# Zero fill issued by the sync engine, row numbers beside the output products, statistics of two groups early, stored tiles awaited later

## What was changed

Four things move. The four transfers of zeros go from ScalarE's instruction stream to the sync engine's, behind the load of group 1's context. In the last group of attention 0, slot numbers and the tile table of group 0 are computed at steps 46 and 47 (before: 41 and 43; the output products begin at step 46). The layer norm statistics of groups 1 and 2 for feed-forward 0 are taken at steps 27 and 40 of that group, into buffers of their own, and those of group 3 between two other pieces of feed-forward 0. On GpSimd, the scatter of groups 1 to 3 goes ahead of the splitting of attention 1's weights, and the wait for all stored tiles goes from the end of feed-forward 0 to group 1's first gather, at step 2 of attention 1.

```diff
@@ -75,8 +75,8 @@
 ROWS0 = (6144, 16384)
 XRING, YRING = 6, 4
 TURN_B_SLOT, ADD0_SLOT, LN_SLOT = 5, 30, 38
-CLEAR_STEP = 8
-ROUTE0_LOGITS, ROUTE0_SHIFT, ROUTE0_EXP, ROUTE0_PARTS, ROUTE0_PLACES, ROUTE0_SLOTS = 29, 31, 33, [35, 36, 37], 39, [41, 43]
+STATS_STEPS = [27, 40]
+ROUTE0_LOGITS, ROUTE0_SHIFT, ROUTE0_EXP, ROUTE0_PARTS, ROUTE0_PLACES, ROUTE0_SLOTS = 29, 31, 33, [35, 36, 37], 39, [46, 47]
 GATHER_STEPS = {(0, 2 + 2 * j): 8 + j for j in range(8)} | {(0, 24 + 3 * j): 16 + j for j in range(8)} \
     | {(1, 24 + 3 * j): 24 + j for j in range(8)}
 ADD_STEPS = {(0, 18): 1, (0, 48): 2, (1, 48): 3}
@@ -272,6 +272,8 @@
     share = sb("share", [P, GROUPS * TILES, K0])
     tile_row, tile_expert = (sb(n, [P, sum(SETTILES0)], I32) for n in ("tile_row", "tile_expert"))
     zeros = sb("zeros", [P, 2 * D])
+    mean_more = sb("mean_more", [P, GROUPS - 1, TILES, 2])
+    rstd_more, vareps_more = sb("rstd_more", [P, GROUPS - 1, TILES]), sb("vareps_more", [P, GROUPS - 1, TILES])
     ntile, first_tile, ends = (sb(n, [P, E0]) for n in ("ntile", "first_tile", "ends"))
     square = sb("square", [P, E0, E0])
     tile_e, tile_x, tile_r = (sb(n, [P, max(SETTILES0)]) for n in ("tile_e", "tile_x", "tile_r"))
@@ -406,6 +408,15 @@
         return phase_sems[-1]
 
     PHASES = ("attn0", "ffn0", "attn1", "ffn1")
+    def moments_of(s, n):
+        return mean_more[:, n - 1, :, :] if s is sems["ffn0"] and n else meanvar[:, :, :]
+
+    def vareps_of(s, n):
+        return vareps_more[:, n - 1, :] if s is sems["ffn0"] and n else vareps[:, :]
+
+    def rstd_of(s, n):
+        return rstd_more[:, n - 1, :] if s is sems["ffn0"] and n else rstd[:, :]
+
     def rows_of(s, n):
         return xn_more[:, n - 1, :, :] if s is sems["ffn0"] and n else xn[:, :, :]
 
@@ -538,7 +549,14 @@
             sp.dma_start(dst, a[name]).then_inc(w_ffn0_in, 16)
         for dst, name in ((bq1[:, :], "bq1"), (bk1[:, :], "bk1"), (bv1[:, :], "bv1")):
             sp.dma_start(dst, a[name]).then_inc(bias1_in, 16)
-        for it in range(1, GROUPS):
+        load_ctx(att0, 1, len(att0.units))
+        sp.wait_ge(cleared, 4)
+        for i, n in enumerate(ROWS0):
+            for rows in (rows_in[i], rows_out[i]):
+                sp.dma_start(rows.rearrange("(p r w) d -> p r (w d)", p=P, w=2),
+                             zeros[:, :].unsqueeze(1).to_broadcast([P, n // (2 * P), 2 * D]))\
+                  .then_inc(sems["ffn0"].cleared, 16)
+        for it in range(2, GROUPS):
             load_ctx(att0, it, len(att0.units))
         for dst, name in ((wo1[:, :, :], "wo1"),
                           (wr1[:, :], "wr1")):
@@ -604,7 +622,12 @@
 
         def ln(s, n):
             pool.wait_ge(s.ln_var, FIRST + n + 1)
-            pool.tensor_tensor(rstd[:, :], vareps[:, :], minus_half[:, :], ALU.pow).then_inc(s.ln_rstd, 1)
+            pool.tensor_tensor(rstd_of(s, n), vareps_of(s, n), minus_half[:, :], ALU.pow).then_inc(s.ln_rstd, 1)
+
+        def stored_to(s, n):
+
+            for j in range(n - YRING, n):
+                pool.wait_ge(s.y_stored[j % YRING], 16 * (j // YRING + 1))
 
         def attention(att, nxt):
             s = att.s
@@ -624,6 +647,8 @@
                     ins.then_inc(s.normed, 1)
                 if step == LN_STATS:
                     ln(*ahead)
+                if ahead is not None and ahead[0] is sems["ffn0"] and step in STATS_STEPS:
+                    ln(ahead[0], STATS_STEPS.index(step) + 1)
                 stack(it, step, ahead)
                 if att is att1 and ahead is not None and ahead[0] is s:
                     if step == CTX_STEP:
@@ -696,16 +721,13 @@
         def gather(n):
 
             g, rest = divmod(n, TILES * K0)
+            if g == 1 and rest == 0:
+                stored_to(sems["ffn0"], NTILES0)
             if g >= 2 and rest == 0:
                 pool.wait_ge(sems["ffn0"].added, g - 1)
             pool.indirect_dma_start(
                 gathered[:, g % 2, rest, :], None, rows_out[int(g > 0)],
                 bass.IndirectOffsetOnAxis(ap=slot_i[:, n:n + 1], axis=0)).then_inc(sems["ffn0"].gathered[g], 16)
-
-        def stored_to(s, n):
-
-            for j in range(n - YRING, n):
-                pool.wait_ge(s.y_stored[j % YRING], 16 * (j // YRING + 1))
 
         def ffn0(nxt):
             s = sems["ffn0"]
@@ -720,22 +742,18 @@
                     pool.wait_ge(s.slots, 1)
                     for n in range(TILES * K0):
                         scatter(n)
-                        if n == 3:
-                            ln(s, 1)
-            ln(s, 2)
-            ln(s, 3)
+                    ln(s, 3)
+            pool.wait_ge(s.slots, 2)
+            for n in range(TILES * K0, GROUPS * TILES * K0):
+                scatter(n)
             pool.wait_ge(w_attn1_in, 16 * 4)
             for i in range(3):
                 split(att1.s, i, [(wqkv1[:, i, :], wqkv1_split[:, i, 0, :], wqkv1_split[:, i, 1, :])])
-            pool.wait_ge(s.slots, 2)
-            for n in range(TILES * K0, GROUPS * TILES * K0):
-                scatter(n)
             pool.wait_ge(att1.s.w_split, 3)
             stored_to(s, SETTILES0[0])
             for n in range(TILES * K0):
                 gather(n)
             ln(nxt, 0)
-            stored_to(s, NTILES0)
 
         def ffn1(nxt):
             pool.wait_ge(w_ffn1_in, 48)
@@ -1253,17 +1271,7 @@
                 act.activation(att.pt[:, n % PTBUF, 0:att.width], bank[TURN_BANK + n % 2][:, 0:att.width], ACT.Copy)\
                    .then_inc(s.turned_act, 1)
 
-            def clear_rows():
-                act.wait_ge(cleared, 4)
-                for i, n in enumerate(ROWS0):
-                    for rows in (rows_in[i], rows_out[i]):
-                        act.dma_start(rows.rearrange("(p r w) d -> p r (w d)", p=P, w=2),
-                                      zeros[:, :].unsqueeze(1).to_broadcast([P, n // (2 * P), 2 * D]))\
-                           .then_inc(sems["ffn0"].cleared, 16)
-
             def step_of(it, step, items, ahead):
-                if att is att0 and it == 0 and step == CLEAR_STEP:
-                    clear_rows()
                 if 0 <= step - att.lag < items:
                     turned_out(it, step - att.lag)
                 if step == LN_OUT:
@@ -1417,9 +1425,9 @@
             chain.link(ins)
             dve.memset(spare[:, 0:1], 0.0)
             for t in range(TILES):
-                ins = dve.bn_aggr(meanvar[:, t, :], stats[:, t, :])
+                ins = dve.bn_aggr(moments_of(s, n)[:, t, :], stats[:, t, :])
             chain.link(ins)
-            dve.tensor_scalar(vareps[:, :], meanvar[:, :, 1], EPS, None, ALU.add).then_inc(s.ln_var, 1)
+            dve.tensor_scalar(vareps_of(s, n), moments_of(s, n)[:, :, 1], EPS, None, ALU.add).then_inc(s.ln_var, 1)
 
         def ln_apply(s, grp, n, last, part=0, parts=1):
 
@@ -1427,7 +1435,8 @@
             if last is not None:
                 dve.wait_ge(last[0].ln_turned, FIRST + last[1] + 1)
             for t in range(part * TILES // parts, (part + 1) * TILES // parts):
-                dve.tensor_scalar(rows_of(s, n)[:, t, :], resid[:, grp * TILES + t, :], meanvar[:, t, 0:1], rstd[:, t:t + 1],
+                dve.tensor_scalar(rows_of(s, n)[:, t, :], resid[:, grp * TILES + t, :],
+                                  moments_of(s, n)[:, t, 0:1], rstd_of(s, n)[:, t:t + 1],
                                   ALU.subtract, ALU.mult).then_inc(s.ln_xn, 1)
 
         def split_x(s, n):
@@ -1608,6 +1617,9 @@
                         if (it, step - t) in ADD_STEPS:
                             add_routed(ADD_STEPS[it, step - t], [t])
                 if ahead is not None and ahead[0] is f0:
+                    if step in STATS_STEPS:
+                        n = STATS_STEPS.index(step) + 1
+                        ln_stats(f0, n, n)
                     if step == ROUTE0_SHIFT:
                         logits_out(0, 7)
                         shifted(0)
@@ -1830,16 +1842,14 @@
                 dve.tensor_copy(h_turned[:, i % 2, :, :].rearrange("p c t -> p (c t)"), bank[2 + i % 2][:, :])\
                    .then_inc(s.tile_hid, 1)
 
-            ln_stats(s, 1, 1)
             ln_apply(s, 1, 1, None)
+            ln_stats(s, 3, 3)
             split_x(s, 1)
-            ln_stats(s, 2, 2)
             ln_apply(s, 2, 2, None)
             logits_out(1, 6)
             add_shared(0)
+            ln_apply(s, 3, 3, None)
             split_x(s, 2)
-            ln_stats(s, 3, 3)
-            ln_apply(s, 3, 3, None)
             add_shared(1)
             logits_out(2, 6)
             split_x(s, 3)
```

## The program it belongs to

```python
x = x + tanh(g_xattn[0]) * xattn0(layernorm(x), ctx_1024, ctx_1024, mask)      # 16 heads of 8
x = x + tanh(g_ffn[0]) * ffn0(layernorm(x))
x = x + tanh(g_xattn[1]) * xattn1(layernorm(x), ctx_1024, ctx_1024, lens)      # 16 heads of 64, causal
x = x + tanh(g_ffn[1]) * ffn1(layernorm(x))                                    # 16 experts, 4 chosen

def ffn0(flat):                     # 8 experts, 2 chosen, hidden width 512
    shared_out = silu(flat @ w1_shared) @ w2_shared
    topk_w, topk_idx = top_k(softmax(flat @ w_router), 2)
    topk_w = topk_w / topk_w.sum(-1)
    # routed_out = sum over the two chosen experts e of
    #              topk_w * (silu(flat @ w1_routed[e]) @ w2_routed[e])
    return shared_out + routed_out
```

## Where the time went without the edit

| what | value |
|---|---|
| median of 3 runs | 1102.02 us (1099.6 to 1106.58) |
| the profiled execution | 1099.06 us, span 1097.3 us |
| TensorE matmul busy | 914.9 us (83%) |
| VectorE busy | 746.8 us (68%) |
| ScalarE busy | 538.7 us (49%) |
| GpSimd busy | 444.1 us (40%) |
| granted TensorE clock, mean | 0.923 of full speed |

### One profiled run, no edit

The page is one execution under the profiler, slowest core; times in us unless marked ns, Lnnn a source line. Parts: engine busy times, 40 slices in busy tenths (PEclk is TensorE's granted clock), DMA queues, the critical chain, the costliest instruction groups (busy, mean ns, idle before and its releaser), DMA issues.

```text
span 1097.3 us, 21212 instructions
## 1 busy us (share of the span) xinstructions
PE 914.9 (83%) x6648; PEld 710.3 (65%) x6648; DVE 746.8 (68%) x2735; ACT 538.7 (49%) x1576; POOL 444.1 (40%) x572
## 2 busy tenths in 40 slices
PE   4338888888678888978799898699788999999997
PEld 1224656565466778956576576476577888778886
DVE  2338888788776335448977968767775866858665
ACT  4358888786333334447566566465612223232221
POOL 3437878686471720037753754544715000000000
PEclk9668999897898999989899899899989999999999
DMA  7894001000020221100000002200000000000000
GB/s 261 305 386 176 11 1 33 1 2 1 10 92 28 90 63 54 48 12 26 8 11 13 10 12 95 112 1 2 2 1 1 1 11 1 1 10 1 11 1 10
DMA packets 47933, 52.57 MB, mean 48 GB/s; under 512 B 5072, under 2 KB 44496, under 8 KB 47056
## 3 DMA queue, kind: packets, MB, share of 16 engines
q1 hardware_dynamic: 23184, 23.95, 6.6%
q10 hardware_dynamic: 22592, 23.07, 5.9%
q0 software_dynamic: 2048, 4.20, 1.3%
HBM read 21.97 MB, written 29.23 MB: 47 GB/s over the span
## 4 chain that ended last, share of the span: by engine, by line
PE 61%; DVE 23%; issue 6%; ACT 3%; ACTq 3%; DMA 2%; POOL 1%; SPq 1%; DVEq 0%; POOLq 0%
PE bank L899 7%; PE bank L885 7%; PE bank L771 6%; PE bank L772 5%; PE bank L773 5%; PE bank L1139 5%; DVE p L1562 4%; PE bank L966 3%; PE bank L916 3%; PE bank L1144 3%; PE bank L1046 3%; ACTq L1260 3%; PE bank L838 3%; PE bank L924 2%; PE bank L1036 2%
## 5 line engine op out<-in xcount | busy, mean ns | idle before, releaser
L623 POOL TENSOR_TENSOR p<-p,rden 128x512 f32<-128x512 f32 (+2 forms) x384 | 256.6, 691 | 191.1 <-DVE rden L1554 190.3
L1243 ACT ACTIVATE p<-p,nmax 128x256 f32<-128x256 f32 (+1 forms) x512 | 241.0, 477 | 109.5 <-DVE nmax L1562 76.9
L1562 DVE CUSTOM_DVE_ANT_0 p<-bank,mask 128x256 f32<-128x256 f32 (+1 forms) x512 | 174.6, 379 | 4.6 <-issue 4.6
L899 PE MATMUL bank<-ident,p 128*128 128x128 f32 x896 | 150.5, 299 | 10.2 <-issue 5.3
L1377 ACT ACTIVATE silu<-bank 128x512 f32<-128x512 f32 x108 | 64.3, 599 | 182.6 <-PE bank L773 182.4
L899 PEld LDWEIGHTS bank<-ident,p 128*128 128x128 f32 x896 | 110.2, 151 | 44.3 <-issue 23.4
L1573 DVE COPY pt<-bank 128x512 f32<-128x512 f32 (+1 forms) x152 | 95.8, 631 | 10.8 <-PE bank L899 10.6
L1800 DVE SCALAR_TENSOR_TENSOR acc<-bank,combine,acc 128x128 f32<-128x128 f32 x256 | 72.1, 344 | 44.8 <-PE bank L1144 41.4
L607 POOL TENSOR_TENSOR rstd<-vareps,minus_half 128x4 f32<-128x4 f32 x16 | 16.5, 1028 | 210.8 <-DVE vareps L1422 210.7
L1243 ACT ACTIVATION_READ_ACCUMULATOR p<-p,nmax 128x1 f32 x512 | 99.7, 195 | 0.0
L771 PE MATMUL bank<-x_high,wup_split 128*128 128x512 f32 x216 | 90.8, 420 | 9.7 <-DVE hidden L1892 8.6
(11 more groups left out here) (243 smaller groups left out, 1881.6 us busy)
## 6 DMA issues: line engine op xcount, KB each, us to landing
rows_in<-zeros ACTq DMA_DIRECT2D x1, 8192.0 KB, 34.1
rows_out<-zeros ACTq DMA_DIRECT2D x1, 8192.0 KB, 48.8
w<-in_w SPq DMA_DIRECT2D x2, 2304.0 KB, 13.7
rows_in<-zeros ACTq DMA_DIRECT2D x1, 3072.0 KB, 10.0
rows_out<-zeros ACTq DMA_DIRECT2D x1, 3072.0 KB, 17.6
x_tile<-rows_in SPq DMA_DIRECT2D x46, 64.0 KB, 1.8
rows_out<-y_tile SPq DMA_DIRECT2D x46, 64.0 KB, 1.6
ctxT<-in_ctxT SPq DMA_DIRECT2D x8, 256.0 KB, 3.4
```

Source lines behind the costliest of these rows:

```text
L623: ins = pool.tensor_tensor(pn, pn, inv, ALU.mult)
L899: ins = pe.transpose(out[:, col:col + P], att.p[:, n % att.pbuf, lo + kt * P:lo + (kt + 1) * P], ident[:, :])
L1243: act.activation(pn, pn, ACT.Exp, bias=nmax[:, n % ITEMS, qt:qt + 1], scale=-1.0, accum_out=den[:, n % ITEMS, qt:qt + 1]).then_inc(s.exped, 1)
L1562: ins = dve.tensor_tensor_reduce(att.p[:, n % att.pbuf, lo:lo + wd], src[:, lo:lo + wd], mask, -1.0, -2 * NEG, ALU.add, ALU.min, accum_out ...
```

## A guess before measuring

Where the change acts first, the kernel was taken as bound by ScalarE's instruction stream, neither arithmetic nor memory. Terms 26 + 4 + 8 - 3 - 3 + 5 = 37 us gave 1065 us, 1053 to 1078 in 8 cases of 10.

## Timing with the edit

The changed kernel takes 1059.38 us (median of 4 runs, 1057.04 to 1061.46), against 1103.9 us of the kernel before beside it: a ratio of 0.96, with a 95% interval of 0.9559 to 0.964. Measured once more on another occasion it took 1059.46 us against 1099.38 us, a ratio of 0.9627 (0.9595 to 0.9659). The two profiled executions differ by less, 1097.3 and 1059.4 us of span, 37.9 us. Runs of one kernel spread over 4 to 12 us here, and mostly the ones with the lower mean granted clock of TensorE are the longer: of the runs of the kernel before on that other occasion, one at 0.931 took 1093.08 us, one at 0.917 took 1103.12 us, and one in a slow state, at 0.638, took 1325.26 us and is left out. A single trace is therefore read by stretches between fixed events, not by its span.

A forecast was written before the change was run, and what follows sets the result against it.

The forecast's parts named there:

- first term of the sum: First group of attention 0: ScalarE, idle 32.51 us behind its issues of zeros, is released; about 26 us gained.
- The other five: Row numbers 4 us, early statistics 8 us saved and 3 us lost, weight splitting 3 us lost, attention 1 start 5 us.
- the lead that the other engines had gained during the wait: First group of attention 0: engines had worked ahead while ScalarE waited; losing that lead costs 6.6 us of the gain.
- The way named for a slower kernel: Attention 0: zeros delay the second context and slow fetches, a 30 us wait later, 1110 us; slower by over 1%: chance 0.01.
- Row numbers beside the output products: End of attention 0: row numbers computed beside the output products fill VectorE's wait of 3.87 us; about 4 us gained.
- Statistics of two groups early: End of attention 0: about 3 us lost on VectorE; waits before row transposes go, with the third group about 8 us saved.
- Splitting attention 1's weights beside the tile loop: Tile loop: splitting beside it instead of ahead of it may slow VectorE's copies; 3 us lost.
- The later wait for stored tiles: Start of attention 1: TensorE's wait of 5.03 us for a context split held on GpSimd behind stored tiles goes; 5 us saved.

## Review

### Why the prediction was right, and which of its steps missed

The time was forecast at 1065 us (1053 to 1078), 37 us less, and came at 1059.4 us, 40 to 45 us less by the medians and 37.9 us by the traces. The main cause is that ScalarE no longer issues the zeros; this one part alone brought the kernel from 1096.85 to 1072.09 us. Only this first term of the sum (26 us) came as forecast. The other five were forecast at 11 us together and came at 11.6 us, but none of them alone: their misses cancel, and that the sum is so near is in this part luck.

**The main cause, ScalarE released from issuing the zeros (forecast 26 us): right.** Four transfers of 22 MB in sum, issued one after the other into one queue, held ScalarE for 32.5 us at step 8 of the first group. With them issued by the sync engine and nothing else changed, the kernel fell from 1096.85 to 1072.09 us, a ratio of 0.9769 (0.9723 to 0.9814), and the four groups of attention 0 ended 24.5 to 28.5 us earlier. The forecast took off 6.6 us for the lead that the other engines had gained during the wait; by these ends it is 4 to 8 us. That the issuer is held by the transfers ahead of it in the queue is shown too: with ScalarE still issuing the same bytes, but with a transfer at each of four steps far apart, each issue took 0.6 us and the time was the same 1072.06 us. The way named for a slower kernel, zeros that delay the second context or slow a busy attention, did not come about: at 385 GB/s beside busy engines attention 0 kept its pace, and the context load issued at 97.69 us was not late, as with the zeros on ScalarE's queue and the sync engine free it was issued at 96.70 us. The Trainium skill, DMA: Bandwidth & Descriptors, under "Issuing engines are not separate DMA queues", says that issuing from several engines only saves the time that the sequencer takes to initiate a transfer, which is usually small beside it. Here that time was 32.5 us on an engine of the critical path, and saving it was about two thirds of the gain.

**Row numbers beside the output products (forecast 4 us): missed, nothing.** The step that failed is that filling VectorE's wait of 3.87 us brings the rest nearer by as much. The wait did go, and the last group is 2.8 us shorter than with the row numbers put back ahead of the products (50.7 us against 53.5). But the numbers take VectorE about 9.5 us (259.31 to 268.78 us in the trace after) and the products 3.8, so TensorE then waits 6.69 us in front of the row transposes, with nothing to do from 265.7 to 272.4 us. Its granted clock is 0.50 (the 1.2 GHz level) from 272 to 276 us, and the transposes and the shared products take 1.09 and 5.54 us; with the numbers put back they took 0.63 and 3.74 us at a granted clock of 1.00. So the next stretch is 2.4 us longer and the gain is given back. The forecast had looked at VectorE's wait alone. In the kernel before, TensorE waited too, inside these products, for a copy that VectorE made only after the row numbers (timelines of VectorE and TensorE, kernel before):

```profile
292.35 0.41 DVE L1583 COPY ctx<-bank 128x256 f32<-128x256 f32 x1
292.82 3.78 PE L966 MATMUL bank<-wo,ctx 128*128 128x128 f32 x16 [5.11 <-DVE ctx L1583]
```

The move shifts this wait of TensorE, with the slow clock behind it, from the products to the transposes.

**Statistics of two groups early (forecast 8 us saved, 3 us lost at the end of attention 0): 7.9 us net, where 5 were forecast.** With the row numbers in their old place and the rest of the change in, the stretch from the update of group 2's rows to the first tile took 80.8 us, against 88.7 before. The two calculations lengthen the last group by about 1 us (53.5 us against 51.8 to 52.7 in the three traces without them), not 3, and the stretch behind it is 9.2 us shorter (27.3 us against 36.5). No run takes the early statistics alone, so this is the sum of all that the change moved in that stretch, the splitting below among it.

**Splitting attention 1's weights beside the tile loop (forecast 3 us lost): missed, no loss.** GpSimd's splits ran from 348 to 358 us, where VectorE only has operations that read TensorE's banks, and tiles 12 to 20 took 30.5 us, against 30.9 before. By the rows this move even took away a wait that the forecast had given to the statistics, the one in front of group 3's transposes. In the kernel before, the splits ran beside VectorE's normalising of that group (timelines of VectorE, GpSimd and TensorE, kernel before; the GpSimd row is the second of its six):

```profile
319.44 6.92 DVE L1430 TENSOR_SCALAR xn_more<-resid,meanvar,rstd 128x128 f32<-128x128 f32 x4 [1.12 <-POOL rstd L607]
320.47 2.40 POOL L686 TENSOR_TENSOR wqkv_split<-wqkv,wqkv_split 128x1024 fp32r<-128x1024 f32 x1
326.50 0.63 PE L765 MATMUL bank<-ident,xn_more 128*128 128x128 f32 x4 [2.56 <-DVE xn_more L1430]
```

Four operations that take 1.11 us elsewhere took 6.92 us, and TensorE waited 2.56 us for them; in the changed kernel they took 2.86 us and TensorE waited for nothing. How much of the 9.2 us is this and how much the statistics is not shown.

**The later wait for stored tiles (forecast 5 us saved): mis-sized twice.** At the start of attention 1 it saves 7.3 us and not 5, as the wait for the second split (0.79 us) goes as well and the products run at the faster clock level (0.40 us each at a granted clock of 1.00, where they took 0.63 at 0.50). But the forecast had no term for what GpSimd does once released: it splits the context of attention 1 at once, in the same microseconds in which VectorE normalises rows for attention 1, and the four operations take 4.74 us instead of 1.12, 3.6 us lost in the tile loop. With the wait put back they took 1.11 us; with the wait moved as in the change and the splits held until VectorE was done, the loss was gone, the gain at the start of attention 1 stayed, and the kernel took 1052.1 us, 9.9 us less than with the wait put back, which was measured beside it; 7.2 us of this are the start of attention 1. The Trainium skill, SBUF — State Buffer, section "Who interferes with whom", says that a `tensor_scalar` on VectorE can enter a mode that needs the ports it shares with GpSimd, and that whichever starts first has them for the whole instruction. The trace agrees: GpSimd's four instructions took 1.03 to 1.26 us back to back, as long as with VectorE done (1.04 to 1.28 us), and VectorE's four end with the last of them.

So the terms are 27.3 (the earlier end of group 2 in the trace after) + 0 + 7.9 + 0 + 7.3 - 3.6 = 38.9 us by the stretches. Tiles 15 to 33 took 42.5 us before, 44.3 in the first trace after and 41.9 in a second trace of the same kernel; such a difference is in the 37.9 us of the first pair. Why the medians differ by 44.5 us in the first measurement and by 39.9 us in the second is not settled; two runs of the kernel before at mean granted clocks of 0.931 and 0.917 differ by 10 us, more than this.

### What to carry to other kernels

Look for an idle stretch of a compute engine that ends "<-issue" while that engine's own queue has long issue rows: large transfers behind each other in one queue hold the engine that issues them until those ahead have nearly all moved. Give them to an engine that has nothing to compute, or space them; either brought the same 25 us here. Before a wait of an engine is taken away, ask what it will do at the new time and whom that blocks, and before work is moved beside other work, compare the two lengths and look for the next engine that waits for it: work of 9.5 us does not vanish behind products of 3.8 us, and here it left TensorE idle and then at half its clock.

### What the hardware showed that was not expected

- An issue behind other large transfers came back when nearly all of them had moved, however large it was itself. In the kernel before, the four issues took 0.63, 4.91, 7.90 and 20.85 us. Estimated from the GB/s of the trace (217 from 33 to 36 us, then 385 to 388), about 2 MB had moved when the second issue came back, 5 MB at the third and 13 MB at the fourth. So of the transfers ahead some 1 to 2 MB were left each time, while the bytes outstanding with its own were 4, 10 and 10 MB. Into a queue that had drained, a transfer of 8192 KB was issued in 0.56 us. Why it is so stays open.
- GpSimd can make VectorE's small operations take several times as long without any row saying so: VectorE's rows show a longer duration and no idle time. Four operations on 128x128 took 1.12 us in one kernel and 4.74 us in the other, and 6.92 us beside GpSimd's weight splits in the kernel before; the row of the other engine in the same microseconds is the only sign. The three row-number operations on 128x32 that took 1.31 us each in the trace after took 0.18 us where GpSimd was idle.
- Writing zeros at 385 GB/s slowed attention 0 by 1 us at most, with its engines 82 to 94% busy at the time (60 to 90 us of the trace after: GpSimd 24.7, ScalarE 28.1 of 30 us): with the transfers spread out, at 107 GB/s in the same stretch, the rows of group 0 were updated at 103.94 us, against 104.93 and 104.65 us.
